# A macaron layer: the second layer norm, the queries, keys, key logs and norms computed as one stage inside the first feed-forward's block

**Trace summary.** One profiled execution on the slowest core, in us unless ns is written; L12 is line 12 of the kernel. 1 busy time (PEld: TensorE's weight loads), 2 busy tenths in 40 slices (PEclk: granted clock), 3 DMA queues, 4 the chain that ended last, 5 costly groups with the idle time before them and its releaser, 6 DMA issues. The chain is left out here.

```text
span 1279.6 us, 42798 instructions
## 1 busy us (share of the span) xinstructions
PE 1111.4 (87%) x18238; PEld 761.0 (59%) x18238; DVE 797.0 (62%) x1878; ACT 709.5 (55%) x1450; POOL 233.3 (18%) x278
## 2 busy tenths in 40 slices
PE   5999855895899999999999799999999998699984
PEld 3454423342577777777777577777777776445442
DVE  6386887463456666666666556656656664339586
ACT  4677865253444554554544544554554553577787
POOL 3100000002322322322322322322322320000000
PEclk9999887797789999999999889999999998799987
DMA  6000000143000000000000000000000000000011
GB/s 196 1 1 1 2 0 1 33 146 101 10 20 12 12 20 12 12 20 12 12 20 11 11 19 11 12 20 12 12 19 12 12 12 3 0 1 1 17 50 66
DMA packets 38458, 30.20 MB, mean 24 GB/s; under 512 B 8064, under 2 KB 34048, under 8 KB 38272
## 3 DMA queue, kind: packets, MB, share of 16 engines
q1 hardware_dynamic: 33664, 19.10, 5.0%
q10 hardware_dynamic: 4608, 8.39, 2.2%
HBM read 14.64 MB, written 12.58 MB: 21 GB/s over the span
## 5 line engine op out<-in xcount | busy, mean ns | idle before, releaser
L2026 DVE TENSOR_TENSOR feats<-pair,gmask 128x1024 f32<-128x1024 f32 x120 | 147.0, 1225 | 132.8 <-PE pair L1624 132.2
L1877 ACT ACTIVATE probs<-pair 128x1024 f32<-128x1024 f32 x120 | 122.3, 1019 | 68.1 <-PE pair L1702 68.1
L2006 DVE TENSOR_REDUCE neg_max<-pair 128x4 bf16<-128x640 f32 (+1 forms) x128 | 104.2, 814 | 78.7 <-PE pair L1576 71.9
L434 PE MATMUL ffn_ps<-ffn_act,packed 128*128 128x512 f32 x192 | 100.8, 650 | 0.0
L396 PE MATMUL ffn_ps<-xn_ch,packed 128*128 128x512 f32 x192 | 93.1, 608 | 0.0
L1624 PE MATMUL pair<-qf_high,kf_high 32*128 32x128 f16 x992 | 91.8, 218 | 0.7 <-ACT kf_tok L1859 0.7
L1624 PE MATMUL pair<-qf_high,kf_low 32*128 32x128 f16 x992 | 91.7, 217 | 0.0
L1624 PE MATMUL pair<-qf_low,kf_high 32*128 32x128 f16 x992 | 91.7, 217 | 0.0
L1845 ACT ACTIVATE q_tok<-q_tok 128x256 f32<-128x256 f32 x32 | 13.4, 418 | 138.1 <-DVE q_tok L1965 138.1
L1692 PE MATMUL pair<-stair_own_r,stair_own_l 128*128 128x256 bf16 x256 | 65.0, 284 | 27.7 <-ACT probs L1877 19.4
L1837 ACT ACTIVATE k_lowhigh<-k,low_rows 128x512 f16<-128x512 f32 x32 | 23.1, 722 | 96.5 <-DVE k L1951 96.5
(11 more groups left out here) (278 smaller groups left out, 3088.7 us busy)
## 6 DMA issues: line engine op xcount, KB each, us to landing
log_k<-logs_sb SPq DMA_DIRECT2D x8, 1024.0 KB, 5.4
log_blk<-log_k ACTq DMA_DIRECT2D x32, 256.0 KB, 2.7
x_tok<-L_attn_x_dram SPq DMA_DIRECT2D x8, 512.0 KB, 8.3
out_dram<-ffn_finals SPq DMA_DIRECT2D x8, 512.0 KB, 2.8
qkv_rows<-L_attn_Wqkv_w_dram SPq DMA_DIRECT2D x1, 768.0 KB, 4.9
packed<-ffn_packed_dram SPq DMA_DIRECT2D x1, 581.5 KB, 4.9
stair_own_r<-max_rows SPq DMA_DIRECT2D x32, 4.0 KB, 2.0
stair_prev_r<-max_rows SPq DMA_DIRECT2D x32, 4.0 KB, 2.0
```

What stands on the lines that cost most here:

```text
L434: nc.tensor.matmul(ps2[:, :], w2[:, k, :], act1[:, k, :], start=(k == 0), stop=(k == MCH - 1)).then_inc(l2_done, 1)
L1877: nc.scalar.activation(probs[:, g, :, :, :].rearrange("p h s q -> p (h s q)"), src.rearrange("p h s q -> p (h s q)"), ACT.Exp)\
L2006: nc.vector.tensor_reduce(neg_max[:, GS * half:GS * (half + 1), ROWS * rows:ROWS * (rows + 1)] .rearrange("p g b -> p b g"), pairs[Q_PAIR[ ...
L2026: m = nc.vector.tensor_tensor(feats[:, g, :, :, :].rearrange("p h s q -> p h (s q)"), src.rearrange("p h s q -> p h (s q)"), flat(gmask[:, ...
```

**Old kernel.**

| | before |
| --- | --- |
| median of 3 runs (lowest to highest) | 1280.29 us (1278.21 to 1284.93) |
| the profiled execution: its time, its span | 1281.49 us, 1279.6 us |
| busy over the span: PE, DVE, ACT, POOL | 87%, 62%, 55%, 18% |
| 215 to 303 us (norm, weights, key logs): PE, DVE, ACT busy; granted clock | 68.7, 51.7, 39.3 us of 88; 0.85 |
| 303 to 1040 us (attention): PE, DVE, ACT, POOL busy; granted clock | 678.9, 445.6, 368.5, 209.0 us of 737; 0.96 |
| start of the attention's first query and key projection, and of the last (31 steps later) | 303.0 us, 1038.6 us |

**Computes.**

```python
x = x + 0.5 * ffn(layernorm(x))       # first feed-forward, 3 cycles of a small coupling network
x = x + attention(layernorm(x))       # 16 heads of 16 channels, 24 random features per head
x = x + 0.5 * ffn(layernorm(x))       # second feed-forward, same weights
# x is 2 x 2048 x 256, float32
...
# attention
qkv = (x @ Wqkv_w.T + Wqkv_b).reshape(b, l, 3, H, DH)
q_prime, q_ls = _sb_features(q, proj, is_query=True)    # exp(xh @ proj.T - |xh|^2 / 2 - max) + EPS
k_prime, k_ls = _sb_features(k, proj, is_query=False)   # the maximum is over all keys of a head
l_scores = q @ k.T * SCALE + mask                       # window of 128
...                                                     # local softmax joined with the causal feature attention
return ctx @ out_w.T + out_b
```

**Change tried.** The blocks of the second layer norm and of the key logs go, and so does the projection of queries and keys in the attention. In their place a stage at the end of the first feed-forward's block works on tiles of 512 tokens: it normalises and turns a tile, splits it into 16-bit halves that stay in SBUF, projects keys and queries (24 matmuls of 512 columns), computes the key logs (8 matmuls of 64 rows) and the query norms, splits keys and queries into high and low parts and stores them as strips to DRAM (12 DMAs a tile, beside the one of the logs). The weights come laid out from the host in two packed arrays, and are split during the feed-forward. In the attention, SyncE loads the strips of a block (three DMAs) two blocks ahead, ahead of the small DMAs of the maxima rows, and the token-major projection of the queries goes.

```diff
-        def layernorm(name, weights):
...
-        def ffn(name, first, last, weights=None):
+        def ffn(name, first, last, stage=None):
...
+                            if first and n == 17:
+                                stage["feature_weights"](pe)
+                            if first and n == 20:
+                                stage["feature_bias_product"](pe)
+                        if first:
+                            stage["tensor"](pe)
...
+                            if first and n == 18:
+                                stage["weights_high"](act)
+                            if first and n == JOBS + 2:
+                                stage["deviations"](act, 0)
+                            if first and n == JOBS + 3:
+                                stage["x_highs"](act, 0)
                             if n >= 4 and order[n - 4][1] == CYCLES - 1:
                                 shift(order[n - 4][0])
+                        if first:
+                            stage["scalar"](act)
...
-                            weights["gpsimd"](pool)
+                            stage["gpsimd"](pool)
+                            stage["low_parts"](pool)
...
+                            if first and n == 14:
+                                stage["prepare"](dve)
+                            if first and n == 19:
+                                stage["weights_low"](dve)
+                            if first and n == 21:
+                                stage["feature_bias"](dve)
+                            if first and n == JOBS + 2:
+                                stage["reciprocals"](dve, 0)
+                                stage["normalise"](dve, 0)
+                            if first and n == JOBS + 3:
+                                stage["normalise"](dve, 1)
                             if n >= 4 and order[n - 4][1] == CYCLES - 1:
                                 finish(order[n - 4][0])
-                                statistics(order[n - 4][0])
+                                if first:
+                                    dve.wait_ge(final_done, 2 * BLK_T * (order[n - 4][0] + 1))
+                                    stage["aggregate"](dve, order[n - 4][0])
+                        if first:
+                            stage["x_lows"](dve, 0)
+                            stage["vector"](dve)
...
+                            stage["sync"](sp)
+                            stage["stores"](sp)
...
-                wq_s = [sb(f"wq_s_{part}", [P, HALVES, HEADS * STRIP], F16, scope) for part in ("high", "low")]
-                wk_s = [sb(f"wk_s_{part}", [P, HALVES, HEADS * STRIP], F16, scope) for part in ("high", "low")]
-                w_vq = [sb(f"w_vq_{part}", [P, HALVES, 2 * DM], F16, scope) for part in ("high", "low")]
+                w_v = [sb(f"w_v_{part}", [P, HALVES, DM], F16, scope) for part in ("high", "low")]
...
+                k_dram = nc.dram_tensor("k_strips", (PER_G, 2, DH, GROUPS, NBLK * P), F16, kind="Internal").ap()
+                q_dram = [nc.dram_tensor(f"q_strips_{part}", (PER_G, 2, DH, GROUPS, NBLK * P), F16, kind="Internal").ap()
+                          for part in ("high", "low")]
...
-                def attention_weights(scope):
...
+                def projections(outer):
...
+                    def stores(sp):
+                        for n in range(STAGES):
+                            tokens = slice(n * TILE, (n + 1) * TILE)
+                            jobs = ((k_high_ready, 0, k_dram, (0,)), (k_low_ready, 1, k_dram, (1,)),
+                                    (q_high_ready, 2, q_dram[0], (0, 1)), (q_low_ready, 3, q_dram[1], (0, 1)))
+                            for ready, part, dst, dups in jobs:
+                                sp.wait_ge(ready, n + 1)
+                                for dup in dups:
+                                    for q in range(2):
+                                        sp.dma_start(dst[:, dup, :, q::2, tokens], split[q * P // 2:(q + 1) * P // 2, n % 2, part, :, :])\
+                                            .then_inc(split_stored[n % 2], 16)
+                            sp.wait_ge(log_kept, (n + 1) * GROUPS)
+                            sp.dma_start(log_k[n * BLK_T:(n + 1) * BLK_T, :, :, :].rearrange("a p g q -> p g a q"),
+                                         logs_of(n).rearrange("p g (a q) -> p g a q", q=P)).then_inc(log_stored[n % 2], 16)
...
+                    def low_parts(pool):
+                        for n in range(STAGES):
+                            for ready, high, source, part in ((k_low_ready, k_high_ready, k32(n), 1), (q_low_ready, q_high_ready, q32(), 3)):
+                                pool.wait_ge(high, n + 1)
+                                if n >= 2:
+                                    pool.wait_ge(split_stored[n % 2], 16 * 12 * (n // 2))
+                                nc.gpsimd.tensor_tensor(split[:, n % 2, part, :, :], source, split[:, n % 2, part - 1, :, :],
+                                                        ALU.subtract).then_inc(ready, 1)
...
+                        def turn(n):
+                            pe.wait_ge(xn_ready, n + 1)
+                            for pair in range(2):
+                                if n > 0:
+                                    pe.wait_ge(x_low_ready, 2 * (n - 1) + pair + 1)
+                                for j in range(2):
+                                    for h in range(HALVES):
+                                        m = nc.tensor.transpose(stage["ps_turn"][:, pair, j, h * P:(h + 1) * P],
+                                                                xn_tok(n)[:, 2 * pair + j, h * P:(h + 1) * P], ident[:, :])
+                                m.then_inc(turned, 1)
+                        def project(n, which):
+                            tokens = slice(n * TILE, (n + 1) * TILE)
+                            w = (w_k, w_q)[which]
+                            for i in range(HALVES):
+                                u = 4 * n + 2 * which + i
+                                if u >= 3:
+                                    pe.wait_ge(kept, u - 2)
+                                for k in range(HALVES):
+                                    for j, (part, x_part) in enumerate(((0, x_high), (1, x_high), (0, x_low))):
+                                        m = nc.tensor.matmul(bank(u), w[part][:, k, i * P:(i + 1) * P], x_part[:, k, tokens],
+                                                             start=(k == 0 and j == 0), stop=(k == HALVES - 1 and j == 2))
+                                m.then_inc(product, 1)
+                        def logs(n):
+                            pe.wait_ge(k_sq_ready, n + 1)
+                            for i in range(HALVES):
+                                for j, (left, right) in enumerate(((lift_k, k32(n)), (lift_sq, k_sq(n)))):
+                                    for q in range(2):
+                                        s = GROUPS * n + 2 * i + q
+                                        if j == 0 and s >= 2:
+                                            pe.wait_ge(log_kept, s - 1)
+                                        own = slice(q * P // 2, (q + 1) * P // 2)
+                                        m = nc.tensor.matmul(log_bank(s), left[own, :, :].rearrange("p h m -> p (h m)"),
+                                                             right[own, i, :], start=(j == 0), stop=(j == 1))
+                                        if j == 1:
+                                            m.then_inc(log_product, 1)
+                        def norms(n):
+                            pe.wait_ge(q_sq_ready, n + 1)
+                            for j in range(BLK_T):
+                                for i in range(HALVES):
+                                    at = (n * BLK_T + j) * HEADS + i * HALF_HEADS
+                                    m = nc.tensor.matmul(norm_bank()[:, at:at + HALF_HEADS], q_sq()[:, i, j * P:(j + 1) * P],
+                                                         head_sum[:, :], start=True, stop=True)
+                            m.then_inc(norm_product, 1)
+                        pe.wait_ge(weights_done, 2)
+                        pe.wait_ge(stage["tok_done"], stage["jobs"])
+                        pe.wait_ge(stage["gate_done"], stage["gates"])
+                        pe.wait_ge(stage["g_act"], 3 * BATCH)
+                        turn(0)
+                        for n in range(STAGES + 1):
+                            if n < STAGES:
+                                pe.wait_ge(x_low_ready, 2 * (n + 1))
+                                project(n, 0)
+                            if n > 0:
+                                logs(n - 1)
+                            if n < STAGES:
+                                project(n, 1)
+                            if n + 1 < STAGES:
+                                turn(n + 1)
+                            if n > 0:
```

(146 more changed lines are left out.)

733 lines of the change are left out of this document (235 added, 498 removed).

**Forecast.** TensorE was taken to bound the attention. From 1280 us, 77 came off for the shorter attention and 32 were added for its later start, giving 1235 us, between 1195 and 1272.

**After the run.** New time over old: 1.044, so slower.

The changed kernel is slower: 1335.65 us, the median of 4 runs (1330.59 to 1346.37), against 1279.62 us before, a ratio of 1.044 (95% interval 1.036 to 1.052). The profiled execution is the longest of the four, with a span of 1344.7 us and a mean granted clock of 0.871 (0.939 before).

A forecast was written before the change was run, and what follows sets the result against it.

The forecast's parts named there:

- 32 were forecast: Before the attention: the new stage makes it start near 335 us instead of 303, 32 us later.
- That TensorE bounds the attention and the removed matmuls lie on its path: Attention: TensorE busy 678.9 of 737 us; removed projection 86 us and narrower value projection 21 us, together 107 us off.
- That the waits would give back 0.9 us a step: Attention: some removed matmul time turns into waits, about 0.9 us a step, 30 us, leaving the attention 77 us shorter.
- the strongest way to the other side: Attention: loads delay each maxima row by 3 us, 96 us over 32 steps, total about 1300 us; slower had chance 0.11.
- That a tile of the stage takes 15 us: New stage: projections, logs, keeping, squaring, splitting and copying take 15 us a tile, 120 us for eight.
- That they should about keep up: New stage: stores of 2.5 MB a tile should about keep up, where 1 MB takes 5.4 us to land.
- That the end of the stage takes 10 us: End of the new stage, before the attention starts: 10 us, added to 120 us for eight tiles.

**Why the prediction was wrong.**

The forecast was 1235 us, 45 us faster; the kernel took 1335.65 us, 56 us slower.

**Main cause.** In the attention, SyncE issues the three loads of a later block's queries and keys just before the two small DMAs that TensorE waits for at the start of the next step. The second of them left 2.0 us after its rows were ready (the median), where it had left after 0.6. In 600 us of the trace the waits that end with this DMA grew from 3.5 to 28.7 us, all waits of the matmul that reads the rows from 19.9 to 33.0 us, and with them TensorE's granted clock fell below 1.00 in 19 of 31 steps, where 5 had fallen before. With nothing changed but the order of these DMAs, loads behind, the kernel took 1269.48 us, 66 us less and 1% faster than before the change, and the 31 steps took 657.9 instead of 727.8 us. This order alone turned a gain into a loss. The second cause is the new stage at the end of the first feed-forward, which delayed the attention by 75 us where 32 were forecast.

**That TensorE bounds the attention and the removed matmuls lie on its path: right.** Taking out 2.7 us of projection and 0.67 us of the value product from each step was reckoned at 107 us, less 30 us for waits, so 77 us. With the loads behind the small DMAs the 31 steps became 82 us shorter, and a step at full clock took 20.9 instead of 23.7 us. In the changed kernel itself only 12 us were left.

**That the waits would give back 0.9 us a step: the step that failed.** Of the 107 us the changed kernel gave back 95, 3.1 us a step: its gain was 12 us instead of 77, and putting the loads behind brought 70 us. The 1.12 us of waiting for the small DMA, from which this step started, came from one step; between 400 and 1000 us only 2 waits of the matmul that reads the rows ended with this DMA, and in 23 the probabilities, which ScalarE makes, came last. That the loads might delay the DMA was foreseen, and even named as the strongest way to the other side (3 us of delay in each step, 96 us). What was not reckoned with is that most of the price is not the wait. Steps at full clock took 21.17 us on average with the loads ahead and 20.88 us with the loads behind, a difference of 0.3 us or 9 us in 31 steps; the other 60 us came from steps that ran at half clock for a part, 24.93 us on average and up to 27.4. TensorE's busy time tells the same: of the 70 us, 51 are the same matmuls taking longer and 19 are idle time. The two-microsecond stretches in which one fall begins (start:end length, then busy us of PE, PEld, DVE, ACT and POOL, the granted clock, the DMA share and GB/s):

```profile
748.00:750.00 2.00, 1.08 (x32) 0.81 (x32) 0.69 (x1) 1.97 (x6) 0.00 (x0) 1.00 0.08 19
750.00:752.00 2.00, 1.61 (x42) 1.38 (x44) 0.00 (x0) 1.03 (x2) 1.20 (x2) 1.00 0.42 123
752.00:754.00 2.00, 2.00 (x24) 0.95 (x20) 1.74 (x2) 0.62 (x1) 0.64 (x1) 0.62 0.06 16
754.00:756.00 2.00, 2.00 (x40) 1.82 (x35) 0.09 (x1) 1.02 (x1) 0.00 (x0) 0.50 0.00 0
756.00:758.00 2.00, 2.00 (x12) 1.86 (x11) 1.23 (x1) 0.00 (x0) 0.00 (x0) 0.50 0.00 0
758.00:760.00 2.00, 2.00 (x12) 1.24 (x10) 1.88 (x9) 0.00 (x0) 0.00 (x0) 0.68 0.00 0
```

TensorE was idle for 1.3 of 4 us around the wait, and then worked without a pause at 1.2 GHz for some 6 us. The step before had nearly the same idle time at the same place (1.1 us) and kept its clock, so the trace does not tell which waits cost a fall. The Trainium skill, page "TensorE: Matmul & The Clock Gate", section "HAM oscillation — how this bites in real kernels", tells of a kernel whose clock falls again and again because TensorE waits for DMAs. The trace agrees in kind, with 19 of 31 steps; none of TensorE's waits between 400 and 1000 us was longer than 2.4 us.

The missing matmuls have a part in this. With 48 unread matmuls put back into each step and the loads still ahead (a single run, 1387.09 us), the wait for the small DMA was as long (31.2 us), but 12 steps instead of 19 fell, at a mean clock of 0.93 instead of 0.88. Whether it is their work that keeps the clock up, or that they close the 11.4 us of waits for the turned context, this run does not tell. With the loads behind, the lighter step kept its clock nearly as well (0.96, 0.97 before).

**That a tile of the stage takes 15 us: right as a sum of work, wrong as a time.** The third and later tiles took 20.2 to 20.4 us. (The forecast's own terms add up to a start at 340 us, not 335, which decides nothing.) Two things hold a tile there, and each is enough. The first is the chain through the engines: project the queries, turn the next tile, make the norms, split, copy the next tile's halves, and only then start on them, after 4 us of idleness and at half clock. With all but two tiles' strip stores left out the tile still took 20.4 us in this order. The second is the stores. That they should about keep up was taken from the store of the logs (1 MB in 5.4 us, so 13.5 us for the 2.5 MB of a tile), but the strips go far slower. In the changed kernel, one stretch with the store of the logs and one with strips only (columns as above):

```profile
256.00:259.00 3.00, 2.80 (x26) 2.63 (x24) 0.81 (x1) 0.10 (x1) 0.00 (x0) 1.00 1.03 307
263.00:275.00 12.00, 10.49 (x34) 3.82 (x33) 4.81 (x7) 4.06 (x6) 2.22 (x2) 0.80 0.27 96
```

The logs move at 307 GB/s with the DMA engines full, the strips at 96 GB/s with a share of 0.27. At these rates the strips of a tile (12 of 128 KB) and its logs take 19.8 us, an estimate; 19.6 us a tile were measured when the chain is broken by turning the next tile early. With both out of the way, chain and most strip stores, a tile took 15.9 us, and the kernel, with the loads behind, 1232.18 us (a single run, whose later queries and keys are not those of the reference): near the forecast, as a sum of work.

**That the end of the stage takes 10 us: too short.** All stores must land before the block ends. From VectorE's last operation of the stage, done at 371.1 us, to the attention's first load at 383.9 us is 12.8 us in which nothing computes. With most strip stores left out the attention's first maxima row came 14 us earlier (386.6 instead of 400.7 us, loads behind in both), and with the next tile turned early as well another 24 us earlier (362.4 us). What remains, 34 us against 328.1 us before the change, is near the 32 us that were forecast for the whole.

**What stays open:** why the strips move at 96 GB/s. A share of 0.27 is the work of about four of the 16 DMA engines (an estimate, 16 times 0.27), and the outermost dimension of the strips in DRAM is 4; no run changed that layout, so the link is not shown. Which queue issues them is not the reason: with half of them issued from ScalarE's queue the share was 0.26 while both queues issued. A tile then took longer, 21.0 us with the next tile turned early and 25.8 us without: ScalarE is part of the chain, and it stood still for 3.3 us before one operation while it issued.

**What to carry to other kernels.**

When loads are put on a queue, look at what the same queue carries that someone waits for, and issue the small awaited transfer first: here the order of three loads and two small DMAs was worth 66 us in 1336. A wait can cost the clock, and the thinner step paid more often (19 of 31 steps below full clock, 12 with unread work put back): price a new wait also by what follows at half clock, not by its own length alone. Price a stage by the chain through its engines from tile to tile and by its stores, not by the sum on the busiest engine, and take the rate of a store from one with the same layout: here 1 MB in 5.4 us, from the store of the logs, stood for strips that went at 96 GB/s.

**What the runs showed of the hardware that was not expected.**

With the same instructions on TensorE, 0.6 us more of idle time a step (76.1 against 57.3 us in 31 steps) went with steps that were 2.3 us longer (70 us in 31), most of it at a lower clock. In the changed kernel issuing a 128 KB store of strips held SyncE for 0.5 to 3.6 us while stores were queued. Such stores alone kept the DMA engines only 0.27 busy, at 96 GB/s, with one queue, and 0.26 busy with two.
